# Modulation rows, decay matrix and last group rearranged in an adaLN block with a diagonal state-space layer

**Profiler page.** One profiled execution on the slowest core, in us unless ns is written; L12 is line 12 of the kernel. 1 busy time (PEld: TensorE's weight loads), 2 busy tenths in 40 slices (PEclk: granted clock), 3 DMA queues, 4 the chain that ended last, 5 costly groups with the idle time before them and its releaser, 6 DMA issues.

```text
span 628.1 us, 11804 instructions
## 1 busy us (share of the span) xinstructions
PE 572.5 (91%) x4378; PEld 511.5 (81%) x4378; DVE 513.0 (82%) x764; ACT 338.9 (54%) x630; POOL 303.3 (48%) x189
## 2 busy tenths in 40 slices
PE   6687777689789999999999999999999999999973
PEld 3565665478779899998999999899999989999873
DVE  4779999978686988888798888978878798888764
ACT  3499998721153547355463644647365463735433
POOL 4799899877930432425243242523324243232523
PEclk9999899999989999999999999999999999999996
DMA  6679986766320002102020210202022020210202
GB/s 196 189 186 249 209 233 137 178 170 176 112 70 1 0 2 68 36 33 67 0 67 0 67 56 10 67 0 67 7 60 67 0 67 0 67 38 31 68 1 67
DMA packets 58566, 48.95 MB, mean 78 GB/s; under 512 B 22283, under 2 KB 53160, under 8 KB 58536
## 3 DMA queue, kind: packets, MB, share of 16 engines
q1 hardware_dynamic: 58224, 48.53, 28.5%
q10 hardware_dynamic: 312, 0.01, 0.0%
HBM read 27.54 MB, written 12.60 MB: 64 GB/s over the span
## 4 chain that ended last, share of the span: by engine, by line
PE 74%; POOL 10%; DVE 7%; issue 4%; ACT 4%; DMA 0%; SPq 0%; POOLq 0%; ACTq 0%; DVEq 0%
PE ps L1165 41%; PE ps L1342 29%; POOL z L554 4%; PE ps L1318 4%; POOL h L570 4%; ACT z L655 1%; POOL rstd L564 1%; ACT zr L679 1%; DVE ps L829 1%; ACT fT L759 0%; DVE hid_lo L1029 0%; DVE bn L829 0%; DVE s L1095 0%; POOL tb L611 0%; DVE ym L874 0%
## 5 line engine op out<-in xcount | busy, mean ns | idle before, releaser
L754 ACT ACTIVATE gel<-ps,fc1b_c 128x512 f32<-128x512 f32 x128 | 87.8, 686 | 188.0 <-PE ps L1165 140.9
L1342 PE MATMUL ps<-fc_hi,hid_hi 128*128 128x256 f32 x512 | 145.7, 285 | 0.2 <-DVE hid_lo L1029 0.2
L1342 PE MATMUL ps<-fc_hi,hid_lo 128*128 128x256 f32 x512 | 144.8, 283 | 0.0
L1342 PE MATMUL ps<-fc_lo,hid_hi 128*128 128x256 f32 x512 | 144.6, 282 | 0.0
L604 POOL TENSOR_TENSOR xr<-s,xr 128x1024 f32<-128x1024 f32 (+1 forms) x17 | 38.7, 2278 | 183.5 <-DVE s L1097 183.5
L1029 DVE TENSOR_TENSOR hid_lo<-gel,hid_hi 128x512 fp32r<-128x512 f32 x128 | 114.1, 891 | 4.4
L1165 PE MATMUL ps<-g_hi,fc_hi 128*128 128x512 f32 x256 | 102.0, 398 | 1.2 <-DVE g_lo L1029 1.2
L1342 PEld LDWEIGHTS ps<-fc_hi,hid_hi 128*128 128x128 f32 x512 | 97.7, 191 | 4.0 <-DVE hid_lo L1029 0.7
L1165 PE MATMUL ps<-g_lo,fc_hi 128*128 128x512 f32 x256 | 100.6, 393 | 0.0
L1342 PEld LDWEIGHTS ps<-fc_lo,hid_hi 128*128 128x128 f32 x512 | 97.8, 191 | 3.2
L1165 PE MATMUL ps<-g_hi,fc_lo 128*128 128x512 f32 x256 | 99.9, 390 | 0.0
(11 more groups left out here) (148 smaller groups left out, 1168.1 us busy)
## 6 DMA issues: line engine op xcount, KB each, us to landing
h<-in_L_attn_x_dram SPq DMA_DIRECT2D x16, 512.0 KB, 4.5
zh<-zr SPq DMA_DIRECT2D x64, 128.0 KB, 2.4
xr<-in_L_attn_x_dram SPq DMA_DIRECT2D x16, 512.0 KB, 4.6
out_dram<-tb SPq DMA_DIRECT2D x15, 512.0 KB, 3.2
toep_d<-kpad SPq DMA_DIRECT2D x16, 256.0 KB, 4.8
toep<-toep_d SPq DMA_DIRECT2D x16, 256.0 KB, 4.0
w_raw<-in_L_attn_fc_w_dram SPq DMA_DIRECT2D x8, 256.0 KB, 4.4
wm<-in_L_wmod_dram SPq DMA_DIRECT2D x1, 1024.0 KB, 12.5
```

Of the source, the lines that this page charges most:

```text
L754: act.activation(gel[:, m % 2, :], f1[:, m % 2, :], ACT.Gelu, bias=fc1b_c[:, m:m + 1]).then_inc(gelu_done, 1)
L1342: last = pe.matmul(by_batch(acc)[:, b, :], g[:, ring, b * P:(b + 1) * P], w[:, m, :], start=m == 0 and n == 0 and b % 2 == 0, stop=m == MB ...
```

**Timings so far.**

- time, median of 3 runs: 631.62 us (629.98 to 632.06)
- profiled execution, its own time: 629.79 us
- span of its profile: 628.1 us
- busy TensorE / VectorE / ScalarE / GpSimd: 572.5 / 513.0 / 338.9 / 303.3 us
- chain that ended last, by engine: TensorE 74%, GpSimd 10%, VectorE 7%, issue 4%, ScalarE 4%

**Reference program.**

```python
def mod_of(c, wmod):                       # six rows of 256 for each of 4 batches
    mod = (silu(c) @ wmod).reshape(4, 6, 1, 256)
    sa, ca, ga, sb, cb, gb = (mod[:, i] for i in range(6))
    ga, gb = (sign(g) * maximum(abs(g), 0.25) for g in (ga, gb))

# x: (4, 2048, 256)
h = layernorm(x) * (1 + ca) + sa
u = layernorm(h) * norm1_w + norm1_b
E = exp(-(softplus(log_tau) * softplus(log_dt))[:, None] * t)     # 64 decays
K = mix @ E                                                       # (256, 2048)
h2 = h + causal_convolution(u, K) + D * u                         # along time
g = layernorm(h2) * norm2_w + norm2_b
g = gelu(g @ fc1_w.T + fc1_b) @ fc2_w.T + fc2_b                   # 256 -> 1024 -> 256
x = x + ga * (h2 + g)
h = layernorm(x) * (1 + cb) + sb
out = x + gb * tanh(h @ w0 @ w1 @ w2 + bias)
```

**Patch.** In the head, the condition's rows are transposed first and the silu is taken on columns (128 x 8) instead of rows (4 x 256); the scale and shift rows are spread by a matmul with the silu column broadcast, straight into PSUM, without the row matmul, the copy by ScalarE and the second spread matmul. VectorE adds the 1 of the scale as it copies. Several operands of the softplus chain move to PSUM, with a few values kept twice, and operations of the chain and the statistics change places. Four GpSimd memsets move behind the first reciprocal root. On TensorE the decay matrix's transpose and the matmuls of the kernel K come ahead of the gates' columns.

In the tail, the last three second-layer blocks of group 15 run first for batches 0 and 1, then for 2 and 3. Group 15 has programs of its own: VectorE adds, takes the statistics, modulates one of two channel blocks and does the gated output, in halves; GpSimd takes only the reciprocal roots, and after them the gate, the sum and the store of group 14 in halves.

```diff
+        both, y_ps, den_ps, s_ps = (ps[:, SIDE_BANK, 3 * P + 2 * i:3 * P + 2 * i + 2] for i in range(1, 5))
+        cond_columns = side[:, 0:KB * B]
...
             if isinstance(group_, int) and group_ == G - 1:
-                piece, place = b // (B // 2), k * (B // 2) + b % (B // 2)
-                return tr[:, piece, place * P:(place + 1) * P]
+                return (tr, f1)[b // (B // 2)][:, k, b % (B // 2) * P:(b % (B // 2) + 1) * P]
...
-                    for p, bs in pieces(i - 2):
-                        sp.wait_ge(out_done, i - 1 + p)
+                    for p, bs in pieces(G - 1) if latest(i) else pieces(i - 2):
+                        if latest(i):
+                            sp.wait_ge(out_before, p + 1)
+                        else:
+                            sp.wait_ge(out_done, i - 1 + p if not isinstance(i, int) or i < G else G - 1 + p)
                         sp.dma_start(dram_group(out_g, i - 2)[:, bs, :], tb_of(i - 2)[:, bs, :]).then_inc(stored, 16)
...
-            alone(pool.memset(kpad[:, :, :], 0.0))
-            alone(pool.memset(f_all[bot, :, :], 1.0))
-            alone(pool.memset(st[top, 0, :, :], 0.0))
-            alone(pool.memset(gk[:, :, :], 0.0))
-            assert steps[0] == POOL_TABLES
...
-            for t in range(-2, FIRST_STEPS["first"]):
+            step(-2, 0)
+            alone(pool.memset(kpad[:, :, :], 0.0))
+            alone(pool.memset(gk[:, :, :], 0.0))
+            alone(pool.memset(st[top, 0, :, :], 0.0))
+            alone(pool.memset(f_all[bot, :, :], 1.0))
+            assert steps[0] == POOL_TABLES
+            for t in range(-1, FIRST_STEPS["first"]):
...
+            def tail():
+
+                for p, bs in pieces(G - 1):
+                    rsqrt(1, G + p, 1, bs)
+                pool.wait_ge(tanh_done, G - 1)
+                pool.wait_ge(f_split, G + 1)
+                for p, bs in pieces(G - 1):
+                    pool.tensor_tensor(tb[:, bs, :], tb[:, bs, :], gb_t[:, bs, :], ALU.mult).then_inc(gated, 1)
+                    pool.wait_ge(gated, G - 1 + p)
+                    pool.tensor_tensor(tb[:, bs, :], tb[:, bs, :], xr[:, 0, bs, :], ALU.add).then_inc(out_before, 1)
+
             def main(i, par):
+                if latest(i):
+                    return tail()
+                if isinstance(i, int) and i > G:
+                    return
                 if live(i - 1):
...
-            act.wait_ge(cond_in, 16)
-            act.activation(silr[:, 0, :], condr[:, :], ACT.Exp, scale=-1.0).then_inc(cond_exp, 1)
+            act.wait_ge(cond_tr, 1)
+            act.activation(silc[:, 0, :], cond_columns, ACT.Exp, scale=-1.0).then_inc(cond_exp, 1)
...
-            act.wait_ge(row_mm, 1)
-            act.wait_ge(tables_set, 1)
-            act.activation(modr[:, CA, :], f1[0:B, 0, 0:C], ACT.Identity, bias=ones[0:B, 0:1]).then_inc(row_copied, 1)
-            act.wait_ge(row_mm, 2)
-            act.copy(modr[:, SA, :], f1[0:B, 1, 0:C]).then_inc(row_copied, 1)
-            act.wait_ge(sp_step, 1)
-            act.activation(spl[:, 1, :], spl[:, 0, :], ACT.Exp, scale=-1.0).then_inc(log_exp, 1)
-
...
             step(-2, 0)
+            act.wait_ge(sp_step, 1)
+            act.activation(y_ps, spl[:, 0, :], ACT.Exp, scale=-1.0).then_inc(log_exp, 1)
...
+                def tanh(k):
+                    for p, bs in pieces(k):
+                        act.wait_ge(fb_done, k + 1 + p)
+                        act.activation(tb_of(k)[:, bs, :], tb_of(k)[:, bs, :], ACT.Tanh).then_inc(tanh_done, 1)
+
+                def tail():
+
+                    for p, bs in pieces(G - 1):
+                        act.wait_ge(nmr_done[1], G + p)
+                        normed(zf, xr[:, 1, :, :], 1, 1, zf_done, bs)
+                        if p == 1:
+                            tanh(G - 2)
+                        act.wait_ge(zf_tr, G + p)
+                        channel_modulated(0, bs)
+                    tanh(G - 1)
+
+                if latest(i):
+                    return tail()
+                if isinstance(i, int) and i > G:
+                    return
...
             v.wait_ge(cond_exp, 1)
-            v.tensor_scalar(silr[:, 0, :], silr[:, 0, :], 1.0, None, ALU.add).then_inc(sil_step, 1)
+            v.tensor_scalar(silc[:, 1, :], silc[:, 0, :], 1.0, None, ALU.add).then_inc(sil_step, 1)
             v.wait_ge(sil_step, 1)
-            v.reciprocal(silr[:, 1, :], silr[:, 0, :]).then_inc(sil_step, 1)
+            v.reciprocal(silc[:, 0, :], silc[:, 1, :]).then_inc(sil_step, 1)
             v.wait_ge(sil_step, 2)
-            v.tensor_tensor(silr[:, 0, :], silr[:, 1, :], condr[:, :], ALU.mult).then_inc(sil_step, 1)
-            v.wait_ge(sil_tr, 1)
-            v.tensor_copy(sil[:, :, :].rearrange("p k b -> p (k b)"), side[:, 0:KB * B]).then_inc(sil_done, 1)
+            v.tensor_tensor(sil[:, :, :].rearrange("p k b -> p (k b)"), cond_columns, silc[:, 0, :], ALU.mult).then_inc(sil_done, 1)
 
             statistics_of(-2, 0)
 
-
+            def scale_of(two):
+
+                v.wait_ge(scale_mm, two + 1)
+                v.tensor_scalar(shift_scale[:, CA, 2 * two:2 * two + 2, :].rearrange("p b c -> p (b c)"), acc[:, two, :], 1.0, None, ALU.add) \
+                    .then_inc(scale_set, 1)
+
+            scale_of(0)
+            rest_of(-2, 0)
+            scale_of(1)
             done = [0]
 
             def chain(ins):
@@ -915,33 +942,28 @@
                 ins.then_inc(sp_step, 1)
                 v.wait_ge(sp_step, done[0])
 
-            absx, y, den, s, s2, total, pos = (spl[:, i, :] for i in range(7))
+            absx, r, s, s2, total, pos = (spl[:, i, :] for i in range(6))
             q = series
             v.wait_ge(logs_in, 48)
             chain(v.scalar_tensor_tensor(absx, logs[:, :], -1.0, logs[:, :], ALU.mult, ALU.max))
+            chain(v.tensor_scalar(pos, logs[:, :], 0.0, None, ALU.max))
+            statistics_of(-1, 1)
             v.wait_ge(log_exp, 1)
-            chain(v.tensor_scalar(den, y, 2.0, None, ALU.add))
-            chain(v.reciprocal(s2, den))
-            chain(v.tensor_tensor(s, y, s2, ALU.mult))
-            chain(v.tensor_tensor(s2, s, s, ALU.mult))
-            chain(v.tensor_scalar(q, s2, 1.0 / (2 * LOG1P_TERMS + 1), None, ALU.mult))
-
-            rest_of(-2, 0)
-
-            for two in range(KB):
-                v.wait_ge(scale_mm, two + 1)
-                v.tensor_copy(shift_scale[:, CA, 2 * two:2 * two + 2, :].rearrange("p b c -> p (b c)"), acc[:, two, :])                     .then_inc(scale_set, 1)
-            statistics_of(-1, 1)
-
+            chain(v.tensor_scalar(den_ps, y_ps, 2.0, None, ALU.add))
+            chain(v.reciprocal(r, den_ps))
+            chain(v.tensor_tensor(s, y_ps, r, ALU.mult))
+            chain(v.tensor_tensor(s_ps, y_ps, r, ALU.mult))
+            chain(v.tensor_tensor(s2, s_ps, s, ALU.mult))
+            chain(v.scalar_tensor_tensor(q, s_ps, 1.0 / (2 * LOG1P_TERMS + 1), s, ALU.mult, ALU.mult))
             for j in range(LOG1P_TERMS - 1, 0, -1):
                 chain(v.scalar_tensor_tensor(q, q, 1.0 / (2 * j + 1), s2, ALU.add, ALU.mult))
 
             rest_of(-1, 1)
 
             chain(v.scalar_tensor_tensor(q, q, 1.0, s, ALU.add, ALU.mult))
-            chain(v.tensor_scalar(pos, logs[:, :], 0.0, None, ALU.max))
             chain(v.scalar_tensor_tensor(total, q, 2.0, pos, ALU.mult, ALU.add))
-            chain(v.scalar_tensor_tensor(nega[:, 0:1], total[:, 0:1], -1.0, total[:, 1:2], ALU.mult, ALU.mult))
+            chain(v.scalar_tensor_tensor(both, q, 2.0, pos, ALU.mult, ALU.add))
+            chain(v.scalar_tensor_tensor(nega[:, 0:1], both[:, 0:1], -1.0, total[:, 1:2], ALU.mult, ALU.mult))
 
             v.wait_ge(mix_tr, 1)
             v.wait_ge(norm1_in, 80)
@@ -950,9 +972,9 @@
             v.tensor_tensor(mix_wide, mixps, n1w_t[:, :], ALU.mult)
             v.tensor_tensor(mixb[top, :], mixps[top, :], n1b_t[top, :], ALU.mult)
             v.tensor_tensor(mixb[HALF:HALF + 1, :], drow[HALF:HALF + 1, :], n1b_t[HALF:HALF + 1, :], ALU.mult).then_inc(mix_step, 1)
+
+            statistics_of(0, 0)
             v.tensor_tensor(dcol[:, 0, :], dcol[:, 0, :], dcol[:, 1, :], ALU.mult).then_inc(k_step, 1)
-
-            statistics_of(0, 0)
...
-            rest_of(0, 0)
-
             v.wait_ge(wz_tr, 1)
             v.tensor_copy(w_z[:, :], side[:, P:2 * P]).then_inc(wz_done, 1)
             v.wait_ge(decay_done, 1)
             v.wait_ge(ident_set, 1)
             v.tensor_copy(d_g[:, :], decay[top, 2, 1:2]).then_inc(dg_done, 1)
+
+            rest_of(0, 0)
...
+                def split_f(n, bs):
+                    v.wait_ge(fT_done, KB * n)
+                    tokens = slice(bs.start * P, bs.stop * P)
+                    v.tensor_copy(f_hi[:, :, tokens], fT[:, :, tokens]).then_inc(f_hi_done, 1)
+                    v.wait_ge(f_hi_done, n)
+                    low_part(f_lo[:, :, tokens], fT[:, :, tokens], f_hi[:, :, tokens], f_split)
+
```

(143 more changed lines are left out.)

22 lines of the change are left out of this document (6 added, 16 removed).

**Effect.** The edit hardly moved the run time (-0.42%).

The change made the kernel slightly faster: 628.53 us in the median of 20 runs (624.7 to 631.28), beside 630.38 us for the kernel before, timed again on the same chip (20 runs, 628.36 to 635.54; the 631.62 us further up are its first three runs). The ratio is 0.9958, with a 95% interval from 0.994 to 0.9977, so about 2.6 us (0.0042 x 630.38).

What follows compares the result with a forecast made beforehand. The prediction took GpSimd, held by VectorE's statistics, to set the head's pace. Head 1.7 plus tail 1.9 gave 3.6 us off 631.6: 628.0 us, range 625.6 to 630.6.

Steps and rivals of the forecast that it cites:

- The slow case: Head pushed back 2 us by the doubled spread and late columns, contention eating the end's gain: 633.8 us; slower 0.08.
- The mechanism of the head: Softplus chain on VectorE: moving one slow operation ahead and giving another a PSUM operand returns about 3.5 us.
- the shift lands about a microsecond later: Head's spread: doubling from 16 to 32 matmuls of 0.45 us makes the shift about a microsecond later, despite the cheaper reciprocal.
- The head's term: First 31 us: 2.5 us earlier at GpSimd's second group, about 0.8 lost behind the gates' columns, 1.7 us net.
- pos may be held: Head, softplus chain: one small VectorE operation left on SBUF may be held by GpSimd's first multiply; no separate size given.
- The tail's term: Last 23 us: halves let VectorE take the first half some 1.6 us earlier; net gain about 1.9 us.
- The contention that the prediction did price: Tail: VectorE operations beside GpSimd take 1.35 us a half, about half that alone; its last operations may too.

**Why the prediction was right on the direction and near on the time, with three of its terms mis-sized.**

The prediction was 628.0 us, 3.6 us less than 631.6, half from the head and half from the tail. The change took 628.53 us, 2.6 us less than the kernel before beside it (ratio 0.9958, 95% interval 0.994 to 0.9977). The sum came near by luck: in the traces a head that was put too small and a tail that was put too large offset one another. The slow case that it gave, 633.8 us, is 0.2 us more than its own terms add up to (631.6 + 2).

**The main cause: the head.** GpSimd had waited 4.46 us for VectorE's statistics, which stood behind a chain of tiny softplus operations; now it waits 0.50 us. The prediction let GpSimd set the pace of the head; in the chain that ended last it is VectorE that does so from 18 to 28 us before the change, and from 10.5 to 22 us after it. With the head's part of the change alone the kernel took 627.8 us, a ratio of 0.9963 (0.9939 to 0.9986); with the tail's part alone it took 629.78 us, 0.9989 (0.9968 to 1.001), which is no measurable difference. The first group's multiply on GpSimd comes 3.0 us earlier, the third group's 6.1 us, the fourth's 4.0 us.

**The mechanism of the head was right.** The prediction said that two small operations, 1.99 and 2.22 us long, were held by GpSimd and would cost little once one came earlier and the other had an operand in PSUM. They took 0.20 and 0.16 us. In another execution of the old head, that of the kernel with the tail's part alone, they took 1.96 and 2.25 us and again ended with GpSimd's instructions. With the chain's operands put back in SBUF, the last of its operations took 0.44 us and ended with GpSimd's addition, 19.11 against 19.09 us. Here the Trainium skill ("SBUF — State Buffer", sections "SBUF: two separate sides" and "Who interferes with whom") says that VectorE and GpSimd share a pair of ports under an exclusive lock, which a VectorE operation with two SBUF inputs needs while GpSimd reads SBUF. By that rule the operation with an operand in PSUM goes beside GpSimd, and the trace agrees: 0.16 us in the midst of GpSimd's addition of 2.35 us.

**The step "the shift lands about a microsecond later" failed.** It landed 3.2 us earlier. What was mis-sized is the price of 0.45 us for each of the spread's 32 matmuls. The spread began 6.2 us earlier (3.75 instead of 9.92 us): the silu is ready at 3.64 instead of 6.36 us, and the row matmul and ScalarE's copies are gone, 3.56 us between the silu and the spread before and 0.11 us after. With 14.4 us for the spread (32 x 0.45, before 7.19) the shift would have landed 1.0 us later, as forecast. But the 32 matmuls took 10.15 us: the first 16 took 6.71 us (0.42 each), the other 16 the 3.44 us left (0.21 each). The price had been read from one execution of the kernel before, in which 16 took 7.19 us; in that of the kernel with the tail's part alone, whose head is the same, they took 3.86 us, and with the head's part alone 32 took 8.61 us. GpSimd's first multiply needs only the scale, the first 16 of them. It came 3.0 us earlier, and then it was the memsets moved ahead of it that set its start: they end at 11.45 us, and the scale stood at 11.18 us (9.58 with the head's part alone, where the multiply still started at 11.69).

**The head's term was too small.** The prediction counted 2.5 us at GpSimd's second round and 0.8 lost behind the gates' columns, 1.7 net. Measured: 6.1 us won and 2.1 lost, 4.0 net at the fourth group. With the silu and the spread back on rows, and the rest changed, 3.8 of the 6.1 us remained; so the rest of the head gave about what the prediction had put on the chain (3.5), and the early scale and shift, which it had counted as a loss of one, gave 2.3. By the kernel's time, too, about half is gone without them: 629.31 us, a ratio of 0.998 (0.9962 to 0.9997). The loss comes from the columns: they hold TensorE from 23.10 to 30.09 us, and with half of them left out the idle time of 2.28 us ahead of the fourth group's multiply was gone.

**What the head wins is not all worth time.** With half of the columns left out, 2.19 us more at the fourth group were 0.8 us at the first matmul of the convolution; with the silu on rows, 3.8 us at the third group were 1.7 at the fourth and 0.2 at that matmul. The old head itself reached it at 132.64 us in one execution and at 131.66 us in another. In the profiled execution of the change, 2.15 us more were lost at the first MLP layer, whose matmuls ran at the lower clock; six of the eight profiled kernels, that with the head alone among them, did not show this, so it belongs to the execution and not to the change. One of the six has the change's program up to the last stage, with two operations swapped there: its 24 matmuls took 5.73 us.

**The step "pos may be held" failed in part.** The small operation left on SBUF (the positive part of the logarithms) took 0.20 us after the change: it had finished before GpSimd's multiply began. With the head alone it took 1.07 us, held not by the multiply but by a memset, and GpSimd's multiply started only 0.16 us later than in the change.

**The tail's term was too large.** The prediction gave it 1.9 us; in the traces the old tail lasted 23.1 and 23.5 us in two kernels and the new one 22.5 to 23.0 us in five, 22.5 in the change. VectorE did take the first half 1.72 us ahead of the last second-layer matmul, as forecast (1.6), and ScalarE began the first norm 3.4 us earlier. The loss came where no term stood. VectorE's program puts the bias addition of the first half ahead of the split of the second, so that the split, whose data were ready at 611.75 us, waited until 613.13 for matmuls of the first half. With these two swapped the kernel took 625.56 us (ratio 0.9923, 0.9896 to 0.9949) and the tail 21.1 instead of 22.5 us, 2.0 us less than before: the size that had been forecast. The contention that the prediction did price came in part: the multiply by the first gate took 0.69 and 0.68 us, not 1.35; the two additions at the end were held, 1.66 and 1.64 us instead of 0.69, and the second of them lies in the chain that ended last. In the kernel with half of the gates' columns left out, whose tail is the same, three such operations lay in it (1.67, 1.59 and 1.63 us).

What stays open: why the first 16 matmuls of the spread ran at half the rate of the others (the granted clock reads 1.00 in both stretches); what the operands in PSUM are worth by themselves in the kernel's time (with them put back in SBUF the third group's multiply came 2.5 us later, but because a load landed late and held up an operation that is the same in both kernels); and why the kernel with half of the columns ran about 4 us below the change, of which its head explains no more than 2.

**What to carry to other kernels.**

A tiny vector operation that sits in the chain of a busy second engine is priced by what it waits for, not by its size: look for rows of some 2 us on a few columns, and move them ahead of the other engine's work or give them an operand in PSUM. When a last stage is cut into halves, write down the program of each engine and ask for every wait in it whether the work behind it is already ready; an operation of the second half put behind a wait of the first undoes the cut. A price for one instruction that was read from one profile may be that of the execution: look for the same instructions in a second profile, as here the same 16 matmuls took 7.19 us in one and 3.86 us in another.

**What the runs showed of the hardware.**

A memset on GpSimd, which reads nothing, also held a VectorE operation. The timeline of the kernel with the head alone:

```profile
9.81 1.80 POOL L573 MEMSET f_all<- 64x2048 f32 x1
...
10.37 0.16 DVE L924 SCALAR_TENSOR_TENSOR spl<-logs 128x2 f32<-128x2 f32 x1 [0.79 <-DMA logs<-in_L_attn_log_dt_dram]
...
10.57 1.07 DVE L925 TENSOR_SCALAR spl<-logs 128x2 f32<-128x2 f32 x1
```

An operation on two columns with one input in SBUF started at 10.57 us and ended at 11.64, with the memset (11.61); in the change the same operation, 0.20 us long, started at 11.28 and ended at 11.48, with that kernel's memset (11.45). The Trainium skill ("SBUF — State Buffer", section "Who interferes with whom") names this form, tensor_scalar, among those that can enter a mode which takes the ports shared with GpSimd; the trace agrees, with 1.07 us. The operation of 10.37 us, which has two inputs in SBUF, was not held: beside the same memset it took 0.16 us. Beside a GpSimd multiply, which reads SBUF, the same operation took 1.47 us in the kernel with the softplus operands in SBUF.

The clock at the first MLP layer differs between kernels that do the same there: 24 matmuls took 5.73 to 5.77 us in six profiled executions and 7.89 and 8.10 us in two (the change, and the change with the softplus operands in SBUF), with granted clocks of 0.53 and 0.79 in the first of the two. The Trainium skill ("TensorE: Matmul & The Clock Gate", section "What's actually happening") says that the clock has the two levels 1.2 and 2.4 GHz, and that the number of slow matmuls of one and the same kernel varies from run to run; the spacings of 0.43 and 0.23 us agree. TensorE had been idle for 1.16 us ahead of the slow matmuls of the change and for 1.20 us ahead of those of the kernel before, which were not slow. A difference of 2 us between two single profiles can be this alone.
